# A decoder layer on one core: another order of the steps of three interleaved stages

## The chip, the cores and the metric

The kernel runs on one core of one Trainium2 chip. The metric is device microseconds of one execution, from a launch with all inputs in the chip's main memory to the output written back there. A lower time is better.

## What is computed

One layer of a decoder, for 16 independent batches of 256 tokens with 256 features: causal self-attention with 16 heads of 16 features and a linear position bias, cross-attention to a context of 120 tokens with 16 heads of 64 features, and a feed-forward part of three matrices, with a layer normalisation after each. Cut to what matters:

```
def attn(x):                       # 16 heads of 16
    scores = einsum('bhqd,bhkd->bhqk', q, k) * 16 ** -0.5 - slope * distance
    return softmax(where(causal, scores, -inf)) @ v  ->  @ Wo.T
def xattn(x, context):             # 16 heads of 64, 120 keys
    return softmax(q @ k.T / 8) @ v  ->  @ Wo + bo
def ffn(x):
    return tanh(x @ weight @ aux_weight1 @ aux_weight2 + bias)
x = layernorm(x + attn(x))
x = layernorm(x + xattn(x, ctx))
x = layernorm(x + ffn(x))
```

Everything is float32. The kernel multiplies the three feed-forward matrices into one, once.

## The kernel before, in words

Each of the five engines runs its own program. SyncE (SP) issues all DMAs, TensorE (PE) does the matrix products, VectorE (DVE), ScalarE (ACT) and GpSimd (POOL) do the rest. They meet by semaphores alone: each step of an engine raises that engine's counter for the stage, and another engine waits for a value of it. Nothing is scheduled by a planner. The order is one list of 49 names, `ORDER` (line 50), and PE, DVE, ACT and POOL all walk through the same list, each doing its own share of a step, or nothing. An engine works through its instructions strictly in this order, so a step that waits holds up all that stand behind it on its engine.

A name is a stage and a step. The stages work on different batches in one iteration, set by `OFFSET` (line 53): X projects q and k of batch i+2 (`X.x` splits the input into a high and a low part, `X.qk` multiplies); A is the self-attention of batch i+1; R (its output projection and normalisation) and B (cross-attention) work on batch i; S (cross output projection and normalisation) and C (feed-forward) on batch i-1. So an iteration of the list does one batch's worth of work, from six stages. `run_iterations` (line 260) writes out the iterations -2 to 1, runs 2 to 13 as a loop, and writes out 14 to 16; in the first and the last ones the stages without a batch are left out.

The steps, with the lines of PE's part:

- `A.n0` to `A.n5` (L481, masks L459): scores for the row maxima. DVE reduces each (`m0` to `m5`, L856). `A.mt` (L487) turns the maxima; ACT copies them to `shift` (L717), and SP writes that into one row of `q_st` by two small DMAs (`shift_row`, L324), for which `A.s0` waits.
- `A.s0` to `A.s5` (L501, masks L459): scores again, keys first, with the shift. ACT takes the exponentials (L730).
- `A.o0`, `A.o1` (L510, L514): values times exponentials. DVE transposes, inverts and multiplies (L863 to L881).
- `R.wo` (L434): output projection; DVE adds the residual and takes the statistics (L818 to L824), POOL the inverse root (L1039, L1041). `R.xn`: DVE normalises (L828).
- `B.cv0`, `B.cv1` (L434): values of the context, 512 columns each; `B.ck` (L434): keys. `B.x1t` (L554): transposes of the normalised input. `B.cq0`, `B.cq1` (L407): queries. Keys, queries and the transposed input are split by ACT (high part) and DVE (low part).
- `B.n0` to `B.n3` (L577), `B.mt` (L582), `B.s0` to `B.s3` (L592, L597): the same as in A, for 16 heads of 64. DVE reduces the maxima (L921), ACT copies the turned ones (L772) and takes the exponentials (L779).
- `B.o0` to `B.o3` (L612): outputs of four heads each. DVE transposes, inverts, transposes and multiplies (L927 to L940). `B.h0` to `B.h3`: ACT casts an output to its high part (L768), POOL subtracts for the low part (L1068).
- `S.wo` (L407, called at L626): cross output projection by 48 matmuls, waits for the low part of the third output. `S.xn`, `C.x2t` (L637), `C.ff` (L407, called at L644), `C.res`, `C.nrm`: normalisation, transposes, feed-forward with ACT's tanh (L790), residual, last normalisation. SP stores the result (L332).

The list also gives out the PSUM. There are two slots of two banks for A, X and R (`ps_A0`, `ps_A1`), and two for B, S and C (`ps_B0`, `ps_B1`). The steps of PE that need a slot take the two in turn, in the order of the list:

```
SLOTS_OF = {"A": "AXR", "B": "BSC"}
FILLS = {k: [s for s in ORDER if s[0] in v and s[2:] not in NO_FILL] for k, v in SLOTS_OF.items()}
...
return ps[pool][FILLS[pool].index(f"{st}.{fill}") % 2]
```

Before a step writes its slot, PE waits in `slot_free` (line 412) for the last reader of the step two places earlier in the same list (`LAST_READER`, line 59). So moving a name changes three things: its place in each engine's program, the slot that it and the steps behind it get, and whose result it waits for.

SP has a list of its own (`iteration`, line 373). In one iteration it stores the result of the batch two back, writes the shift row (after `A.mt`), loads the next context (after `B.cv1`), loads x, writes q and k of `X.qk` to scratch memory, and reads them back in the layout of `q_st` and `k_st`; `A.n0` and `A.n1` of the next iteration wait for the two halves.

Of the kernel before, what the change touches and what calls it, by code (L numbers as in the profile page):

```python
# [46 lines left out]

ORDER = ("A.n0 S.wo A.n1 R.wo S.xn A.n2 R.xn B.cv0 C.x2t A.v X.x A.n3 C.ff B.x1t C.res A.n4 B.ck B.cq0 A.n5 "  # L50
         "C.nrm B.cq1 A.mt B.n0 X.qk B.n1 A.s0 B.n2 A.s1 B.n3 A.s2 B.mt B.cv1 B.s0 A.o0 B.s1 A.s3 B.o0 A.s4 "
         "B.s2 B.h0 B.o1 A.s5 B.s3 B.h1 B.o2 B.o3 A.o1 B.h2 B.h3").split()
OFFSET = {"X": 2, "A": 1, "R": 0, "B": 0, "S": -1, "C": -1}
NO_FILL = ("xn", "res", "nrm", "x", "h0", "h1", "h2", "h3")
BY_BANK = ("ck", "cq0", "cq1", "qk")
SLOTS_OF = {"A": "AXR", "B": "BSC"}
FILLS = {k: [s for s in ORDER if s[0] in v and s[2:] not in NO_FILL] for k, v in SLOTS_OF.items()}

# [16 lines left out]
def steps_of(stage, parts=None):  # L75

    steps = [s[2:] for s in ORDER if s[0] == stage]
    if parts is None:
# [30 lines left out]
def build_layer(nc, xT, x, cT, wqT, wkT, wvT, woS, xwq, xwk, xwv, xwo, bo, fwT, fa1, fa2, fb,  # L109
# [3 lines left out]
    with ExitStack() as ctx:  # L113
# [146 lines left out]
        def run_iterations(eng, before={}, **stages):  # L260


            def iteration(i):
                for step in ORDER:
                    b = i + OFFSET[step[0]]
                    if not isinstance(i, int):
                        stages[step[0]](step[2:], b, True)
                    elif 0 <= b < NB:
                        stages[step[0]](step[2:], b, b > 0)
# [872 lines left out]
```

## Time and profile before

| what | value |
|---|---|
| time, median of 3 runs | 965.21 us (964.54 to 967.6) |
| the profiled execution's own time | 973.47 us |
| its span, first to last instruction | 971.6 us |
| PE busy | 869.9 us, 90% of the span, 9168 matmuls |
| PE weight loads (beside the matmuls) | 682.6 us, 70% |
| DVE busy | 632.2 us, 65% |
| ACT busy | 359.3 us, 37% |
| POOL busy | 173.8 us, 18% |
| mean granted clock of PE | 0.948 |

The profile was taken on one execution by the hardware. Busy time is the time in which at least one instruction of the engine ran; PE's matmuls overlap each other, so its busy time counts a stretch once. The granted clock is the share of PE's full speed that the chip let it have; 1.00 is the upper level, 2.4 GHz, and 0.50 the lower, 1.2 GHz. A timeline row gives the start in us from the span's start, the length, the engine, the line of the code, the operation with its output and its inputs, and in brackets the idle time of the engine just ahead of it, with what ended that.

### The profile page before, as it was taken

The page shows a single profiled execution, that of the slowest core. Times are in us where ns is not written, and L with a number is a line of the kernel's source. Part 1 is how long each engine was busy: PE and PEld are TensorE (multiplying, and loading weights), DVE is VectorE, ACT ScalarE, POOL GpSimd, SP SyncE. Part 2 cuts the span into 40 slices and gives each one's busy share as a digit, 9 for nine tenths or more (in the row PEclk, how much of TensorE's full clock was granted, in tenths as well). Part 3 has the DMA queues.
Part 4 walks back from the last instruction along what each step waited for, and adds up shares of the span by engine and source line. Part 5 has one row for each costly group of instructions (what it writes and reads, how often), then busy time and mean ns, then how long its engine had stood idle before and what let it go on. Part 6 is the DMA issues. An engine that isn't in the chain of part 4 may idle for free.

```text
span 971.6 us, 24029 instructions
## 1 busy us (share of the span) xinstructions
PE 869.9 (90%) x9168; PEld 682.6 (70%) x9168; DVE 632.2 (65%) x1182; ACT 359.3 (37%) x569; POOL 173.8 (18%) x198
## 2 busy tenths in 40 slices
PE   3478999999999999999999999999999999999874
PEld 3357677786868778786868778686868777775744
DVE  6326575676758676776758676775758676675542
ACT  2032424335252524344252524344252524334230
POOL 2001030212213030212213030212213030212111
PEclk9568898999999999999999999999999998998986
DMA  5640210304031220304030210303030210300000
GB/s 183 185 148 20 85 52 25 113 24 125 11 114 31 81 64 19 115 22 123 18 112 25 87 58 28 106 22 123 22 114 20 92 52 30 94 23 6 11 1 11
DMA packets 64304, 63.04 MB, mean 65 GB/s; under 512 B 9016, under 2 KB 60344, under 8 KB 63952
## 3 DMA queue, kind: packets, MB, share of 16 engines
q1 hardware_dynamic: 64272, 62.59, 20.8%
q8 instruction: 23, 0.38, 0.2%
q14 instruction: 9, 0.07, 0.0%
HBM read 41.31 MB, written 20.97 MB: 64 GB/s over the span
## 4 chain that ended last, share of the span: by engine, by line
issue 40%; PE 34%; DVE 14%; POOL 7%; ACT 2%; SPq 2%; DMA 1%; POOLq 0%; DVEq 0%; ACTq 0%
PE ps_B L407 15%; PE ps_B L434 6%; POOL cq_lo L1068 5%; PE ps_A L407 4%; DVE nmax L856 2%; DVE r L818 2%; PE ps_A L481 2%; PE ps_B L612 1%; DVE nmax_x L921 1%; PE ps_A L459 1%; SPq L320 1%; DVE h_f L967 1%; POOL rs L1041 1%; PE ps_B L637 1%; DVE mv L824 1%
## 5 line engine op out<-in xcount | busy, mean ns | idle before, releaser
L856 DVE TENSOR_REDUCE nmax<-ps_A 128x4 f32<-128x1024 f32 (+1 forms) x96 | 116.8, 1219 | 23.9 <-PE ps_A L459 21.6
L1068 POOL TENSOR_TENSOR cq_lo<-x,cq_hi 128x512 fp32r<-128x512 f32 x32 | 40.7, 1273 | 436.8 <-ACT cq_hi L768 436.8
L749 ACT COPY cv<-ps_B 120x512 f32<-120x512 f32 x32 | 18.8, 587 | 204.1 <-PE ps_B L434 204.1
L407 PE MATMUL ps_B<-w_xo_hi,cq_hi 128*128 128x256 f32 x256 | 74.5, 291 | 12.5 <-POOL cq_lo L1068 12.5
L863 DVE STREAM_TRANSPOSE turned<-ps_A 128x512 f32<-128x512 f32 x32 | 22.8, 712 | 95.6 <-PE ps_A L514 95.6
L779 ACT ACTIVATE p_x<-ps_B 120x1024 f32<-120x1024 f32 x64 | 65.5, 1025 | 40.9 <-PE ps_B L597 40.9
L612 PE MATMUL ps_B<-p_x,cv 120*32 120x256 f32 x1024 | 68.1, 383 | 12.1 <-DVE x L940 8.8
L459 PE MATMUL ps_A<-mask_b,ident_b 64*128 64x256 bf16 (+2 forms) x768 | 78.2, 282 | 0.0
L407 PE MATMUL ps_B<-x_hi,w_xq_hi 128*128 128x256 f32 x256 | 74.8, 292 | 0.0
L730 ACT ACTIVATE p_old<-ps_A 128x1024 f32<-128x1024 f32 x64 | 65.4, 1024 | 24.3 <-PE ps_A L459 24.2
L407 PE MATMUL ps_B<-w_xo_hi,cq_lo 128*128 128x256 f32 x256 | 72.7, 284 | 0.0
L407 PE MATMUL ps_B<-w_xo_lo,cq_hi 128*128 128x256 f32 x256 | 72.6, 284 | 0.0
L481 PE MATMUL ps_A<-k_st,q_st 50*128 50x256 f32 (+1 forms) x512 | 55.7, 318 | 18.3 <-DMA k_st<-scr_k_lo 13.0
L407 PE MATMUL ps_B<-x_hi,w_xq_lo 128*128 128x256 f32 x256 | 71.9, 281 | 0.0
L407 PE MATMUL ps_B<-x_lo,w_xq_hi 128*128 128x256 f32 x256 | 71.7, 280 | 0.0
L921 DVE TENSOR_REDUCE nmax_x<-ps_B 128x8 f32<-128x960 f32 x64 | 70.7, 1147 | 1.3 <-PE ps_B L577 1.3
L434 PE MATMUL ps_B<-w_xv,c_T 96*120 96x512 f32 x128 | 70.1, 674 | 0.0
L927 DVE STREAM_TRANSPOSE turned<-ps_B 128x256 f32<-128x256 f32 x64 | 28.5, 446 | 60.5 <-PE ps_B L612 60.5
L481 PEld LDWEIGHTS ps_A<-k_st,q_st 50*128 50x128 f32 x512 | 37.7, 195 | 39.2 <-issue 21.1
L407 PEld LDWEIGHTS ps_B<-w_xo_hi,cq_hi 128*128 128x128 f32 x256 | 49.5, 193 | 18.5 <-POOL cq_lo L1068 11.5
L764 ACT CAST cq_hi<-ps_B 128x512 fp32r<-128x512 f32 x64 | 37.6, 587 | 65.8 <-PE ps_B L407 65.8
L909 DVE TENSOR_TENSOR cq_lo<-ps_B,cq_hi 128x512 fp32r<-128x512 f32 x64 | 44.1, 690 | 27.3 <-ACT cq_hi L764 27.2
(140 smaller groups left out, 2217.5 us busy)
## 6 DMA issues: line engine op xcount, KB each, us to landing
q_st<-scr_q_hi SPq DMA_DIRECT2D x128, 64.0 KB, 2.1
k_st<-scr_k_hi SPq DMA_DIRECT2D x128, 64.0 KB, 2.1
x_T<-in_xT SPq DMA_DIRECT2D x16, 256.0 KB, 2.9
scr_q_hi<-q_hi SPq DMA_DIRECT2D x16, 256.0 KB, 3.1
scr_q_lo<-q_lo SPq DMA_DIRECT2D x16, 256.0 KB, 3.2
scr_k_hi<-k_hi SPq DMA_DIRECT2D x16, 256.0 KB, 3.4
scr_k_lo<-k_lo SPq DMA_DIRECT2D x16, 256.0 KB, 3.5
q_st<-scr_q_lo SPq DMA_DIRECT2D x64, 64.0 KB, 2.1
```

The lines of the kernel that those rows point to most:

```text
L407: mm = nc.tensor.matmul(dst, lhs(a, k), rhs(c, k), start=(first and n == 0), stop=(last and n == 3 * len(ks) - 1))
L434: mm = nc.tensor.matmul(dst, lhs(k), rhs(k), start=(first and k == ks[0]), stop=(last and k == ks[-1]))
L459: mm = nc.tensor.matmul(diag, ident_b[rows, part, :], mask_b[rows, which, part, 0:per, sub], start=False, stop=True, skip_group_check=True)
L481: nc.tensor.matmul(S[:, j, i * keys:(i + 1) * keys], q_st[rows, m, qt], k_st[rows, m, 0:keys], start=(i == 0), stop=True, skip_group_check ...
L612: mm = nc.tensor.matmul(dst, wt, p_x[0:NK, n % 2, 2 * (j % 2) + j // 2, :], start=True, stop=True, tile_position=(0, SLOT * j))
L730: nc.scalar.activation(dst, S[:].rearrange("p k c -> p (k c)"), ACT.Exp, scale=HD ** -0.5).then_inc(s, 1)
L764: nc.scalar.copy(cq[0][:, m:m + 2].rearrange("p m c -> p (m c)"), S[:, bank, :]).then_inc(s, 1)
L779: nc.scalar.activation(p_x[0:NK, n % 2].rearrange("p j c -> p (j c)"), S[0:NK].rearrange("p k c -> p (k c)"), ACT.Exp, scale=DX ** -0.5).t ...
L856: nc.vector.tensor_reduce(dst, src, AX.X, ALU.max, negate=True).then_inc(s, 1)
L909: nc.vector.tensor_tensor(lo, S[:, bank, :], hi.bitcast(F32), ALU.subtract).then_inc(s, 1)
L921: nc.vector.tensor_reduce(nmax_x[:, t, 8 * half_:8 * half_ + 8].rearrange("p (i j) -> p j i", j=2), S[:, :, 0:4 * NK].rearrange("p j (i c) ...
L1068: nc.gpsimd.tensor_tensor(lo, o_raw[n % 2][:], hi.bitcast(F32), ALU.subtract).then_inc(sems["pool_b"], 1)
```

## The change

Only the list is changed. The same 49 names stand in it, in another order, and nothing else in the code differs:

```diff
-ORDER = ("A.n0 S.wo A.n1 R.wo S.xn A.n2 R.xn B.cv0 C.x2t A.v X.x A.n3 C.ff B.x1t C.res A.n4 B.ck B.cq0 A.n5 "
-         "C.nrm B.cq1 A.mt B.n0 X.qk B.n1 A.s0 B.n2 A.s1 B.n3 A.s2 B.mt B.cv1 B.s0 A.o0 B.s1 A.s3 B.o0 A.s4 "
-         "B.s2 B.h0 B.o1 A.s5 B.s3 B.h1 B.o2 B.o3 A.o1 B.h2 B.h3").split()
+ORDER = ("A.n0 S.wo R.wo S.xn A.n1 B.cv0 C.x2t R.xn A.v C.ff A.n2 A.n3 X.x C.res B.x1t B.ck A.n4 A.n5 C.nrm B.cq0 "
+         "A.mt B.cq1 B.n0 A.s0 A.s1 B.n1 A.s2 B.n2 B.n3 X.qk B.cv1 B.mt A.o0 B.s0 B.s1 A.s3 B.o0 B.o1 B.h0 A.s4 B.s2 "
+         "B.h1 A.s5 B.s3 B.o2 B.h2 B.o3 A.o1 B.h3").split()
```

The programs of SP and POOL come out the same, instruction for instruction. Those of PE, DVE and ACT hold the same instructions as before, in another order. At three places the prediction looks closely.

The first is DVE from the last self-attention maxima (`nmax`, L856) to the low parts of q and k (L838); the cross maxima (`nmax_x`, L921) are B.n0 to B.n3. Before:

```order
L856 TENSOR_REDUCE nmax<-ps_A0 128x2x2
L902 TENSOR_TENSOR ck_lo<-ps_B1,ck_hi 128x480 x2
L909 TENSOR_TENSOR cq_lo<-ps_B0,cq_hi 128x512 x2
L856 TENSOR_REDUCE nmax<-ps_A1 128x2x2
L828 TENSOR_SCALAR h_f<-r2,mv2,rs2 128x256 x2
L909 TENSOR_TENSOR cq_lo<-ps_B1,cq_hi 128x512 x2
L921 TENSOR_REDUCE nmax_x<-ps_B0 128x2x4
L838 TENSOR_TENSOR q_lo<-ps_A1,q_hi 128x512
L838 TENSOR_TENSOR k_lo<-ps_A1,k_hi 128x512
L921 TENSOR_REDUCE nmax_x<-ps_B1 128x2x4
L921 TENSOR_REDUCE nmax_x<-ps_B0 128x2x4
L921 TENSOR_REDUCE nmax_x<-ps_B1 128x2x4
```

With the change:

```order
L856 TENSOR_REDUCE nmax<-ps_A0 128x2x2
L856 TENSOR_REDUCE nmax<-ps_A1 128x2x2
L828 TENSOR_SCALAR h_f<-r2,mv2,rs2 128x256 x2
L909 TENSOR_TENSOR cq_lo<-ps_B0,cq_hi 128x512 x2
L909 TENSOR_TENSOR cq_lo<-ps_B1,cq_hi 128x512 x2
L921 TENSOR_REDUCE nmax_x<-ps_B0 128x2x4
L921 TENSOR_REDUCE nmax_x<-ps_B1 128x2x4
L921 TENSOR_REDUCE nmax_x<-ps_B0 128x2x4
L921 TENSOR_REDUCE nmax_x<-ps_B1 128x2x4
L838 TENSOR_TENSOR q_lo<-ps_A0,q_hi 128x512
L838 TENSOR_TENSOR k_lo<-ps_A0,k_hi 128x512
```

All four cross maxima now come in a row, ahead of the low parts of q and k; the last two maxima of A stand together, and the last normalisation (`h_f`, L828) comes ahead of the low parts of the queries.

The second is DVE at the first two cross outputs, B.o0 and the beginning of B.o1 (the number behind `ps_B` is the slot). Before:

```order
L927 STREAM_TRANSPOSE turned<-ps_B0 128x256
L929 RECIPROCAL rec<-turned 128x8
L932 STREAM_TRANSPOSE den<-rec 128x256
L940 TENSOR_TENSOR x2<-ps_B0,den 128x512
L927 STREAM_TRANSPOSE turned<-ps_B0 128x256
```

With the change:

```order
L927 STREAM_TRANSPOSE turned<-ps_B0 128x256
L929 RECIPROCAL rec<-turned 128x8
L932 STREAM_TRANSPOSE den<-rec 128x256
L940 TENSOR_TENSOR x2<-ps_B0,den 128x512
L927 STREAM_TRANSPOSE turned<-ps_B1 128x256
```

The second output is read from the slot `ps_B1` instead of `ps_B0`, where the first one lies.

The third is ACT from the exponential of B.s0 to the end of an iteration; `p_x` is an exponential of B, `p_old` and `p_new` are of A, and the casts to `cq_hi` are the high parts of the outputs B.o0 to B.o3. Before:

```order
L779 ACTIVATE p_x<-ps_B0 120x1024
L779 ACTIVATE p_x<-ps_B1 120x1024
L730 ACTIVATE p_old<-ps_A0 128x1024
L730 ACTIVATE p_old<-ps_A1 128x1024
L779 ACTIVATE p_x<-ps_B1 120x1024
L768 CAST cq_hi<-x2 128x512
L730 ACTIVATE p_new<-ps_A0 128x1024
L779 ACTIVATE p_x<-ps_B1 120x1024
L768 CAST cq_hi<-h_f 128x512
L768 CAST cq_hi<-x2 128x512
L768 CAST cq_hi<-h_f 128x512
```

With the change:

```order
L779 ACTIVATE p_x<-ps_B0 120x1024
L779 ACTIVATE p_x<-ps_B1 120x1024
L730 ACTIVATE p_old<-ps_A0 128x1024
L768 CAST cq_hi<-x2 128x512
L730 ACTIVATE p_old<-ps_A1 128x1024
L779 ACTIVATE p_x<-ps_B0 120x1024
L768 CAST cq_hi<-h_f 128x512
L730 ACTIVATE p_new<-ps_A0 128x1024
L779 ACTIVATE p_x<-ps_B1 120x1024
L768 CAST cq_hi<-x2 128x512
L768 CAST cq_hi<-h_f 128x512
```

The cast of the first output now stands ahead of the second exponential of A in this stretch, and that of the second output ahead of the last two; the third cross exponential reads `ps_B0` instead of `ps_B1`.

## Rows read from the trace of the kernel before

**Rows 1.** The page, part 1: busy time, share, instructions of each engine.
```profile
PE 869.9 (90%) x9168; PEld 682.6 (70%) x9168; DVE 632.2 (65%) x1182; ACT 359.3 (37%) x569; POOL 173.8 (18%) x198
```

**Rows 2.** Timeline of POOL (start, us, line, operation): low part of a third output.
```profile
126.69 1.27 POOL L1068 TENSOR_TENSOR cq_lo<-x,cq_hi 128x512 fp32r<-128x512 f32 x1 [1.41 <-ACT cq_hi L768]
...
184.14 1.27 POOL L1068 TENSOR_TENSOR cq_lo<-x,cq_hi 128x512 fp32r<-128x512 f32 x1 [1.40 <-ACT cq_hi L768]
...
782.57 1.27 POOL L1068 TENSOR_TENSOR cq_lo<-x,cq_hi 128x512 fp32r<-128x512 f32 x1 [1.41 <-ACT cq_hi L768]
...
840.09 1.27 POOL L1068 TENSOR_TENSOR cq_lo<-x,cq_hi 128x512 fp32r<-128x512 f32 x1 [1.42 <-ACT cq_hi L768]
...
895.42 1.27 POOL L1068 TENSOR_TENSOR cq_lo<-x,cq_hi 128x512 fp32r<-128x512 f32 x1 [1.41 <-ACT cq_hi L768]
```

**Rows 3.** Timeline of PE: the five waits of one iteration, idle time in brackets.
```profile
457.60 0.39 PE L407 MATMUL ps_B<-w_xo_hi,cq_hi 128*128 128x256 f32 x1 [0.59 <-POOL cq_lo L1068]
...
466.58 0.39 PE L481 MATMUL ps_A<-k_st,q_st 50*128 50x256 f32 x2 [0.26 <-DVE nmax L856]
...
491.00 0.44 PE L577 MATMUL ps_B<-ck_hi,cq_hi 64*128 64x120 f32 x4 [0.38 <-DVE nmax_x L921]
...
493.12 0.39 PE L582 MATMUL ps_B<-ident,nmax_x 128*16 128x128 f32 x2 [0.68 <-DVE nmax_x L921]
...
502.86 0.42 PE L612 MATMUL ps_B<-p_x,cv 120*32 120x256 f32 x4 [0.53 <-DVE x L940]
```

**Rows 4.** Stretches: length, busy PE, PEld, DVE, ACT, POOL, granted clock, DMA share, GB/s.
```profile
165.00:170.00 5.00, 5.00 (x31) 2.63 (x33) 0.00 (x0) 1.49 (x2) 0.00 (x0) 0.50 0.27 57
...
820.00:825.00 5.00, 5.00 (x21) 2.41 (x19) 0.00 (x0) 1.31 (x3) 0.00 (x0) 0.50 0.09 26
```

**Rows 5.** Timeline of PE: first matmul of X.qk, the step behind it, B.cv1.
```profile
485.42 0.39 PE L407 MATMUL ps_A<-x_hi,w_q_hi 128*128 128x256 f32 x1
...
488.46 0.32 PE L577 MATMUL ps_B<-ck_hi,cq_hi 64*128 64x120 f32 x2
...
493.35 1.88 PE L434 MATMUL ps_B<-w_xv,c_T 96*120 96x512 f32 x4
```

**Rows 6.** Timeline of DVE: the last three cross maxima together.
```profile
489.80 3.27 DVE L921 TENSOR_REDUCE nmax_x<-ps_B 128x8 f32<-128x960 f32 x3
```

**Rows 7.** Timeline of PE, last attention batch: A.mt, then A.s0 behind the shift row.
```profile
868.21 0.38 PE L487 MATMUL ps_A<-ident,nmax 128*16 128x128 f32 x2
...
872.01 0.50 PE L501 MATMUL ps_A<-q_st,k_st 51*128 51x256 f32 x4 [1.58 <-DMA q_st<-shift]
```

**Rows 8.** Timeline of DVE: first and last operation of output B.o1.
```profile
450.03 0.45 DVE L927 STREAM_TRANSPOSE turned<-ps_B 128x256 f32<-128x256 f32 x1 [1.62 <-PE ps_B L612]
...
451.23 0.69 DVE L940 TENSOR_TENSOR h_f<-ps_B,den 128x512 f32<-128x512 f32 x1
```

**Rows 9.** The page, part 5: the exponentials of the cross part.
```profile
L779 ACT ACTIVATE p_x<-ps_B 120x1024 f32<-120x1024 f32 x64 | 65.5, 1025 | 40.9 <-PE ps_B L597 40.9
```

**Rows 10.** Timeline of ACT: the cast of a cross output to its high part.
```profile
448.97 0.61 ACT L768 CAST cq_hi<-x 128x512 fp32r<-128x512 f32 x1
```

**Rows 11.** Timeline of PE: starts of B.s2, A.s5, B.s3, B.o2, B.o3.
```profile
446.75 0.36 PE L592 MATMUL ps_B<-cq_hi,ck_hi 64*120 64x256 f32 x2
...
449.89 0.66 PE L501 MATMUL ps_A<-q_st,k_st 51*128 51x128 f32 x8
...
450.55 0.47 PE L592 MATMUL ps_B<-cq_hi,ck_hi 64*120 64x256 f32 x2
...
451.98 1.07 PE L612 MATMUL ps_B<-p_x,cv 120*32 120x256 f32 x16
...
453.30 1.05 PE L612 MATMUL ps_B<-p_x,cv 120*32 120x256 f32 x16
```

## The prediction, before the kernel ran

> **What bounds the kernel now.** I read the page first. TensorE (PE) is busy 869.9 of 971.6 us [rows 1], so only its idle time and its clock can give anything back. Then the timeline of POOL: the low part of the third cross output is made once per batch, just ahead of S.wo, and its starts give the period. From 184.14 to 782.57 lie 11 periods, 54.40 us each; the two beside them are longer, 57.45 (126.69 to 184.14) and 57.52 (782.57 to 840.09); the one with the last attention batch takes 55.33 [rows 2]. So the time is some 13 periods and two ends.
>
> Then PE's timeline inside a period. It has five waits: S.wo 0.59 for POOL, A.n2 0.26 for a maximum, B.n3 0.38 and B.mt 0.68 for maxima, B.o1 0.53 for the output before it [rows 3]; together 2.44. A wait costs a little more than its idle time: the 24 matmuls of X.qk run from 485.42 to 488.46, 0.127 apart, while the first is shown as 0.39 long [rows 5], so without a wait a step starts up to 0.26 before the shown end of the one ahead. I take 0.12 per wait, 0.6 for five, and get 3.0 us per period as the most that an order can win.
>
> Last, the clock by stretches. Behind B.mt in the two long periods it stands at 0.50, the lower level (1.2 GHz), in 165 to 170 and in 820 to 825, with PE shown busy all through [rows 4]. What PE did before was the pair of waits at B.n3 and B.mt. A fall costs 57.45 - 54.40 = 3.05 and 57.52 - 54.40 = 3.12 us; the eleven periods with the same two waits had none.
>
> **Maxima between projections.** No instruction is added or removed on any engine; the same tiles are computed, and SP's and POOL's programs stay as they are. B.n0 to B.n3 now come ahead of X.qk, and B.cv1 ahead of B.mt. Three cross maxima in a row take DVE 3.27 us [rows 6], 1.09 each, and B.mt needs the last of four. PE now runs X.qk (488.46 - 485.42 = 3.04) and B.cv1 (1.88, both [rows 5]) between B.n3 and B.mt: 4.9 us of cover for at most two reductions left, 2.2 us. So 0.38 and 0.68 go. DVE then does the low parts of q and k after the maxima; X.qk ends about 1.9 us before PE has finished B.cv1, and SP waits for B.cv1 before it writes q and k anyway, so their DMAs move by nothing. What comes late instead: A.s0, A.s1 and A.s2 now stand closer, and A.s2 takes the slot that the exponential of A.s0 must free. B.n1, A.s0, B.n2 and A.s1 run from 488.46 to where the wait of B.n3 began, 491.00 - 0.38 = 490.62 [rows 3, 5], 0.54 each. A.s1 and B.n1, 1.08, so cover the 1.03 of that exponential [rows 9] but for its pick-up on both sides: 0.1 of wait, and as much at B.n1. X.qk after A.s2 costs nothing.
>
> **First two outputs on different slots.** B.o1 no longer writes where B.o0's result is still being read, so its 0.53 goes. DVE takes 1.9 us per output (450.03 to 451.23 + 0.69, [rows 8]). Now B.s2 and B.s3 take the slots of B.o0 and B.o1: B.o1 (1.32 as B.o2, 451.98 to 453.30) and A.s4 (0.66 at most, as A.s5) cover the first output's 1.9 [rows 11] but for some 0.2, and B.s3 waits 0.05.
>
> Then ACT. Its queue in the tail becomes cast, exp, exp, cast, exp, exp, where the first cast waits for B.o0's result, and the exponential of A.s4, although its scores are there earlier, stands behind it. Two casts of 0.61 [rows 10] and four exponentials of 1.025 [rows 9] are 5.3 us until the exponential that B.o3 reads; overlaps of 0.1 between neighbours make it 5.1. PE's work in that time is B.s2, A.s5, B.s3, B.o2. From [rows 3, 11]: B.s2 runs from 446.75 until the wait of B.o1 began (502.86 - 0.53, a period of 54.40 earlier: 447.93), 1.18; A.s5 0.66 (449.89 to 450.55); B.s3 1.43 at most, 1.15 without the end of its wait for a slot; B.o2 1.32 (451.98 to 453.30): 4.35 in all. B.o3 so waits about 0.75: between 0, if the casts hide, and 1.3, with one cast more.
>
> **S.wo.** Now it starts 5.62 after B.o2 (451.98 to 457.60, [rows 3, 11]), and that is the chain through DVE, ACT and POOL. With the new 0.75 ahead of B.o3, PE itself takes 6.0 from B.o2 to S.wo, and the chain is ready 0.4 earlier. The 0.59 of S.wo has thus moved to B.o3 rather than gone.
>
> **Output projections first.** R.wo directly behind S.wo gives A.n1 time until its slot is read: the 0.26 at A.n2 goes. In return DVE does R's statistics before S's normalisation, and C.x2t and C.ff come near their operands: ties, 0.1 taken, 0 to 0.3 possible (as A.n2's wait now). The tanh ahead of the cast in X.x, and C.res ahead of B.x1t's low part, cost nothing, since B.cq0 comes over 4 us later; if that cover were gone, at most the 1.8 us of those statistics.
>
> **Sum.** Per period, old waits 3.04, new ones 0.75 + 0.25 + 0.2 + 0.1 = 1.3, difference 1.74; I take 1.6, with 0.14 off for ties, so 52.8 us; bounds 1.0 and 2.4. Thirteen periods: 20.8 (13 to 31). The last attention batch has no X.qk, so 54.40 - 3.04 = 51.4 would be due in place of 55.33: 3.97 too much, of which 1.58 is the wait for the shift row [rows 7]; A.mt ahead of B.cq1 takes that and part of the rest, 3.0 (0 to 4.0). The iteration ahead of the thirteen, which has no S and no C yet, gains as one period does, 1.6 (0 to 3.2); the last nothing. Falls of the clock: both gone would be 6.2, none 0; since the three timed runs lie 3.06 apart, one fall's price, they hardly have the same number, and I take one, 3.1. In all 20.8 + 3.0 + 1.6 + 3.1 = 28.5. The profiled execution's own 973.47 becomes 945.0. It lies 8.26 above the median 965.21; I take the same 28.5 off the median: **936.7 us**.
>
> **Rivals.**
> Late rows (0.13): the shift row becomes the new wait. From A.mt's start to A.s0 it takes 872.01 - 868.21 = 3.80 [rows 7]. The new cover is A.mt 0.23 (493.12 to 493.35, [rows 3, 5]), B.cq1 with 24 matmuls like X.qk 3.04, and B.n0 0.54: 3.81, a tie. If the store of the output that now goes out just before delays it by half of the 1.58 once seen, 0.8 x 13 = 10.4 are lost: 947.1. Against it: the row's transfers are small, and the store is issued before A.mt.
>
> Clock (0.08), the side of slower: the new waits lie close together in the tail, and if the clock falls behind B.o3 in each iteration, 14 x 3.1 = 43.4 is paid and no fall is saved: 965.2 - 25.4 + 43.4 = 983.2. It decides from 9 falls (25.4 / 3.1 = 8.2). For it: two falls came behind waits of 0.38 and 0.68. Against: eleven periods had those, and the tail's 0.53 and 0.59, without one. The Trainium skill, "TensorE: Matmul & The Clock Gate", section "A second HAM failure mode: psum-queue depth-cycling", speaks for this rival: short idles between groups of matmuls that cycle through PSUM banks can make the clock swing between its levels. By that rule the new slots would give 983.2; the eleven periods above disagree, the two long ones agree.
>
> The tail alone bounds (0.04), so that the change does not do what it says: time won ahead of A.o0 would be waited for at S.wo again. Price 0: 965. Against it: the chain there hangs on B.o2, which moves along with PE.
>
> **How the numbers follow.** My forecast has 0.75, late rows 0.13, clock 0.08, no change 0.04. The range 924 to 952 reaches from 2.4 per period with ends and nearly all falls won (965.2 - 31 - 6 - 4) to 1.0 per period and nothing else (965.2 - 13); it takes in late rows, and leaves out the other two rivals and 0.08 of the forecast's edges. This kernel's measurement can tell about 0.3%, 3 us: faster 0.88, same 0.04, slower 0.08.
>
> **What would show it.** Right: periods near 52.8; no idle at B.n3, B.mt and B.o1; 0.6 to 0.9 at B.o3 put down to ACT's exponential; S.wo without wait; no stretch at 0.50 behind B.mt. Late rows: idle at A.s0, released by a DMA. Clock: stretches at 0.50 in the tail. I am wrong if periods stay above 54 or the idle time of PE per period is over 2 us.

## The result and the profile after

The changed kernel takes **924.42 us** (median of four runs, 919.86 to 926.25); the kernel before, run beside it, 966.4 (964.54 to 971.36). The ratio is 0.952, 95% interval 0.9481 to 0.9559: 42 us faster, where 28.5 were forecast. The time lies at the lower end of the range, 924.

The two executions that were profiled, one of each kernel (the profiled pair), lie further apart, 971.6 against 924.4 us of span, 47.2. Part 1 of the page of the changed kernel (busy time, share, instructions), to be held against [rows 1]:

```profile
PE 847.1 (92%) x9168; PEld 685.9 (74%) x9168; DVE 635.8 (69%) x1182; ACT 351.1 (38%) x569; POOL 173.8 (19%) x198
```

The instructions are the same, yet PE's busy time is 22.8 us shorter: more went than idle time. The timeline of POOL (start, length, engine, line, operation, idle time ahead) has the low part of the third cross output once per batch, as in [rows 2]:

```profile
118.61 1.27 POOL L1068 TENSOR_TENSOR cq_lo<-x,cq_hi 128x512 fp32r<-128x512 f32 x1 [2.82 <-ACT cq_hi L768]
170.29 1.27 POOL L1068 TENSOR_TENSOR cq_lo<-x,cq_hi 128x512 fp32r<-128x512 f32 x1 [2.82 <-ACT cq_hi L768]
...
792.55 1.27 POOL L1068 TENSOR_TENSOR cq_lo<-x,cq_hi 128x512 fp32r<-128x512 f32 x1 [2.91 <-ACT cq_hi L768]
842.16 1.27 POOL L1068 TENSOR_TENSOR cq_lo<-x,cq_hi 128x512 fp32r<-128x512 f32 x1 [2.81 <-ACT cq_hi L768]
898.77 1.27 POOL L1068 TENSOR_TENSOR cq_lo<-x,cq_hi 128x512 fp32r<-128x512 f32 x1 [2.99 <-ACT cq_hi L768]
```

Thirteen periods take 792.55 - 118.61 = 673.94 us, 51.84 each, none longer than 52.0. Before they took 840.09 - 126.69 = 713.40 [rows 2]: eleven of 54.40 and two of about 57.5. The two kernels thus differ as follows:

| stretch of the profiled pair | difference, us |
|---|---|
| up to the first third output | 126.69 - 118.61 = 8.08 won |
| 13 periods | 713.40 - 673.94 = 39.46 won |
| 14th period, the last attention batch | 55.33 - 49.61 = 5.72 won |
| 15th period | 49.48 - 56.61 = 7.13 lost |
| from the last third output to the end | (971.6 - 944.90) - (924.4 - 898.77) = 1.1 won |

The 39.46 are 13 x 2.54 (54.40 less about 51.86), 33.0, and two falls of the clock that did not come, 6.4.

In one of these periods PE waits twice, in place of the five waits of [rows 3]. From PE's timeline, with B.n0 and A.s0, then the first two outputs:

```profile
454.43 0.38 PE L487 MATMUL ps_A<-ident,nmax 128*16 128x128 f32 x2
...
458.35 0.51 PE L501 MATMUL ps_A<-q_st,k_st 51*128 51x256 f32 x4
...
460.16 0.66 PE L501 MATMUL ps_A<-q_st,k_st 51*128 51x128 f32 x8 [0.31 <-ACT p_old L730]
...
470.87 1.07 PE L612 MATMUL ps_B<-p_x,cv 120*32 120x256 f32 x16
...
472.19 1.05 PE L612 MATMUL ps_B<-p_x,cv 120*32 120x256 f32 x16
...
479.31 1.07 PE L612 MATMUL ps_B<-p_x,cv 120*32 120x256 f32 x16 [0.50 <-ACT p_x L779]
```

The rows at 460.16 (A.s2, for the exponential that frees its slot) and 479.31 (B.o3, for its exponential) are the two waits, 0.81 together instead of 2.44. B.o0 and B.o1 (470.87, 472.19) follow each other with no idle time. A.s0 (458.35) shows none in its bracket, yet the shift row is late: the weight load of the same step, in the timeline of PEld, waits for it,

```profile
458.35 0.30 PEld L501 LDWEIGHTS ps_A<-q_st,k_st 51*128 51x128 f32 x4 [0.26 <-DMA q_st<-shift]
```

and so, by 0.26 to 0.28, in 11 of the 13 periods, 2.9 us in all.

The loss in the 15th period is the clock. The stretches (length, busy PE, PEld, DVE, ACT, POOL, granted clock, DMA share, GB/s), one from a steady period and one from the 15th:

```profile
463.00:468.00 5.00, 5.00 (x48) 3.39 (x50) 2.21 (x3) 2.35 (x5) 0.00 (x0) 1.00 0.01 1
...
855.00:860.00 5.00, 4.12 (x18) 3.82 (x19) 2.03 (x4) 0.47 (x2) 1.29 (x1) 0.52 0.00 0
```

The first holds B.cv1 and B.mt, where the clock stood at 0.50 in the long periods of [rows 4]; here it is 1.00. The second is late, where there is little left to fill PE's gaps. It follows two waits of PE 2.1 us apart, at C.x2t and C.ff:

```profile
853.76 0.63 PE L637 MATMUL ps_B<-ident,x 128*128 128x128 f32 x4 [0.89 <-DVE x L828]
855.88 0.55 PE L407 MATMUL ps_B<-w_f_hi,x_hi 128*128 128x256 f32 x1 [1.49 <-DVE x_lo L960]
```

The kernel before has the same two waits in its own 15th period, at 907.01 and 909.13, and its clock stays at 1.00 behind them:

```profile
910.00:915.00 5.00, 4.66 (x41) 4.42 (x40) 2.96 (x8) 1.66 (x3) 0.00 (x0) 1.00 0.00 0
```

In all, the 15th period of the changed kernel has some 24 us at 0.50, that of the kernel before some 7.

### The profile page after: what moved, and what is told of

Its sections match the earlier page's. It is cut to its first block, busy times and chain, and to the rows that moved or that the text cites. A ratio compares the mean times of both kernels' runs of the same rounds, so it can differ in the third digit from the quotient of the medians.

```text
span 924.4 us, 24030 instructions
## 1 busy us (share of the span) xinstructions
PE 847.1 (92%) x9168; PEld 685.9 (74%) x9168; DVE 635.8 (69%) x1182; ACT 351.1 (38%) x569; POOL 173.8 (19%) x198
## 4 chain that ended last, share of the span: by engine, by line
PE 62%; DVE 16%; ACT 7%; issue 7%; SPq 3%; DMA 3%; POOL 0%; DVEq 0%; ACTq 0%; POOLq 0%
PE ps_B L407 17%; PE ps_B L434 9%; PE ps_A L407 8%; DVE nmax L856 5%; PE ps_B L612 5%; PE ps_A L510 3%; PE ps_B L592 3%; ACT p_old L730 3%; PE ps_A L434 3%; PE ps_A L459 3%; PE ps_A L481 3%; PE ps_A L501 3%; DMA q_st<-shift 3%; ACT p_x L779 2%; PE ps_B L577 2%
## 5 line engine op out<-in xcount | busy, mean ns | idle before, releaser
L856 DVE TENSOR_REDUCE nmax<-ps_A 128x4 f32<-128x1024 f32 (+1 forms) x96 | 113.9, 1215 | 17.2 <-PE ps_A L459 15.0
L921 DVE TENSOR_REDUCE nmax_x<-ps_B 128x8 f32<-128x960 f32 x64 | 70.8, 1149 | 6.8 <-PE ps_B L577 6.8
L434 PE MATMUL ps_B<-w_xv,c_T 96*120 96x512 f32 x128 | 63.1, 616 | 1.2 <-DVE nmax_x L921 1.2
L434 PE MATMUL ps_B<-c_T,w_xk 96*128 96x120 f32 x512 | 63.1, 284 | 0.0
L434 PEld LDWEIGHTS ps_B<-c_T,w_xk 96*128 96x128 f32 x512 | 61.7, 201 | 0.3 <-DVE h_f L967 0.3
L501 PE MATMUL ps_A<-q_st,k_st 51*128 51x128 f32 (+1 forms) x512 | 50.1, 299 | 12.1 <-ACT p_old L730 4.9
```

Of the source, the lines that this page charges most:

```text
L434: mm = nc.tensor.matmul(dst, lhs(k), rhs(k), start=(first and k == ks[0]), stop=(last and k == ks[-1]))
L501: nc.tensor.matmul(S[:, j, i * nq:(i + 1) * nq], k_st[rows, m, keys], q_st[rows, m, qs], start=(i == 0), stop=True, skip_group_check=True)
L856: nc.vector.tensor_reduce(dst, src, AX.X, ALU.max, negate=True).then_inc(s, 1)
L921: nc.vector.tensor_reduce(nmax_x[:, t, 8 * half_:8 * half_ + 8].rearrange("p (i j) -> p j i", j=2), S[:, :, 0:4 * NK].rearrange("p j (i c) ...
```

## The experiments

"Short" is the most frequent length of a period; a long one is over it by 1.7 us or more. Each ratio is against runs of the kernel before on the same chip; their medians were 966.4, 970.48 (e1 to e4), 969.91 (e5 to e7) and 967.6 (e8, e9). The waits are those of one short period (of a long one in e9). The fourth column is the start of the first third output.

| kernel | time, us | ratio (95%) | first third output | short | PE's waits | long, of 13 |
|---|---|---|---|---|---|---|
| before | 966.4 | | 126.69 | 54.40 | five, 2.44 | 2 |
| after | 924.42 | 0.952 (0.948 to 0.956) | 118.61 | 51.87 | two, 0.81 | 0 |
| e1, maxima alone | 941.83 | 0.972 (0.966 to 0.978) | 123.11 | 52.98 | four, 1.59 | 0 |
| e2, outputs alone | 965.99 | 0.995 (0.992 to 0.998) | 122.46 | 53.85 | five, 1.98 | 4 |
| e3, projections alone | 958.26 | 0.990 (0.986 to 0.993) | 116.44 | 53.62 | four, 2.18 | 3 |
| e4, after, A.n2 ahead of C.ff | 919.78 | 0.949 (0.943 to 0.955) | 119.71 | 51.73 | two, 0.76 | 0 |
| e5, e4 with a later cast | 919.58 | 0.948 (0.944 to 0.952) | 121.89 | 51.68 | two, 0.67 | 0 |
| e6, e5 with S.wo's wait split | 910.96 | 0.940 (0.937 to 0.942) | 123.51 | 51.20 | one, 0.28 | 0 |
| e7, after without the maxima | 963.59 | 0.992 (0.989 to 0.996) | 119.84 | 53.09 | four, 1.74 | 8 |
| e8, e7 with B.cv1 ahead of B.mt | 931.2 | 0.962 (0.952 to 0.972) | 120.47 | 52.17 | two, 0.87 | 0 |
| e9, e7 with B.mt ahead of A.s2 | 1002.07 | 1.035 (1.024 to 1.046) | 120.74 | none | four, 2.53 | 13 |

The diffs show the stretch of the list in which names change place.

**e1_maxima: the middle part of the change alone, on the kernel before.**

```diff
-B.ck B.cq0 A.n5 C.nrm B.cq1 A.mt B.n0 X.qk B.n1 A.s0 B.n2 A.s1 B.n3 A.s2 B.mt B.cv1 B.s0 A.o0
+B.ck A.n5 C.nrm B.cq0 A.mt B.cq1 B.n0 A.s0 A.s1 B.n1 A.s2 B.n2 B.n3 X.qk B.cv1 B.mt A.o0 B.s0
```

> The order before with the middle part alone changed: A.s0 to B.n3 ahead of X.qk, B.cv1 ahead of B.mt, A.mt ahead of B.cq1, A.o0 ahead of B.s0; for A.mt's sake A.n5 comes ahead of B.cq0. The waits at B.n3 and B.mt (0.38 and 0.68 idle) should go, and one of 0.31 at A.s2 come, as in the whole change. Theory 1, a wait of PE costs its idle time and 0.2 more each: period 54.40 - 1.06 - 0.4 + 0.31 + 0.2 = 53.45. Theory 2, a wait costs its idle time and the rest of the gain is from other places: 53.65. If the clock falls of the kernel before hang on the pair of waits at B.n3 and B.mt, no period is longer by 3 here; if falls come by chance, one to three are.

Measured: 941.83 us (941.03 to 942.72). The waits at B.n3 and B.mt are gone, S.wo's, A.n2's and B.o1's are there, and A.s2 has a new one of 0.27. The period is 52.98, and none is long.

**e2_outputs: the tail alone, on the kernel before.**

```diff
-B.o0 A.s4 B.s2 B.h0 B.o1 A.s5 B.s3 B.h1 B.o2 B.o3 A.o1 B.h2 B.h3
+B.o0 B.o1 B.h0 A.s4 B.s2 B.h1 A.s5 B.s3 B.o2 B.h2 B.o3 A.o1 B.h3
```

> The order before with its tail alone changed: B.o1 directly behind B.o0, so B.o0 and B.o1 take the two slots and B.s2, B.s3 follow them. The wait at B.o1 (0.53) goes, that of S.wo (0.59) moves to B.o3 (about 0.5, for ACT's exponential), those at A.n2, B.n3 and B.mt stay. Theory 1 (idle and 0.2 per wait; one wait fewer, 0.62 less idle): period 53.6. Theory 2 (idle alone): 53.8. The two waits ahead of the clock falls are still there, so if the falls hang on them, one to three periods of the fourteen are longer by about 3.

Measured: 965.99 us (961.39 to 968.98). The waits at S.wo and B.o1 are gone, a new one of 0.49 at B.o3 and one of 0.17 at B.s2 have come. The period is 53.85, and four of thirteen are long.

**e3_projections: the first part alone, on the kernel before.**

```diff
-A.n0 S.wo A.n1 R.wo S.xn A.n2 R.xn B.cv0 C.x2t A.v X.x A.n3 C.ff B.x1t C.res A.n4 B.ck B.cq0 A.n5 C.nrm B.cq1 A.mt
+A.n0 S.wo R.wo S.xn A.n1 B.cv0 C.x2t R.xn A.v C.ff A.n2 A.n3 X.x C.res B.x1t B.ck A.n4 A.n5 C.nrm B.cq0 B.cq1 A.mt
```

> The order before with its first part alone changed: R.wo directly behind S.wo, A.n2 with A.n3 and A.n4 with A.n5. The wait at A.n2 (0.26) goes, the other four stay. Theory 1: period 54.40 - 0.26 - 0.2 = 53.95, and 0.1 to 0.2 less if pairs of the same step save time; theory 2: 54.15. The clock falls stay, one to three of about 3. The first batches, ahead of the first low part of a third output, took 8.1 less in the whole change: if R.wo early is the reason, most of that shows here; if the end of a clock fall is, under half.

Measured: 958.26 us (953.56 to 964.79), and only A.n2's wait is gone. Of the three parts, the maxima take 54.40 - 52.98 = 1.42 off the period, the outputs 0.55, the projections 0.78; together 2.75, and the whole change 2.53. The parts nearly add up, so no part lives by another's cover. In time they don't look so even, since the long periods come on top: e1 has none, e2 has four and e3 three, where the kernel before has two. Those of e2 and e3 give back part of what their short periods win.

The projections won most against what was reckoned. Step by step on PE (start of a step to start of the next, one period of each kernel), e3 against before: R.wo with the wait behind it 2.25, now 1.82; A.n2 and A.n3, apart, 0.62 each, together 1.08; A.n4 and A.n5 0.62 and 0.61, together 1.08; B.cq0 and B.cq1 3.02 and 2.95, together 5.79; S.wo with its wait 5.80, now 5.71; against that A.v, C.ff and B.ck 0.07 to 0.09 longer each, B.x1t 0.03 shorter. From A.mt on the steps agree within 0.02. So beside the idle time of 0.26 some 0.5 was won where PE goes from one step to the next. PE's timeline of e3 shows R.wo with A.n1 behind it, and the pair A.n2, A.n3, which is 455.74 - 455.25 = 0.49 apart where one such step took 0.62:

```profile
446.94 1.89 PE L434 MATMUL ps_A<-w_o,o_s 128*128 128x256 f32 x8
...
448.76 0.66 PE L481 MATMUL ps_A<-k_st,q_st 50*128 50x128 f32 x8
...
455.25 0.50 PE L481 MATMUL ps_A<-k_st,q_st 50*128 50x256 f32 x4
...
455.74 0.48 PE L481 MATMUL ps_A<-k_st,q_st 50*128 50x256 f32 x4
```

**e4_split_pair: the changed kernel, with that pair taken apart again.**

```diff
-A.v C.ff A.n2 A.n3
+A.v A.n2 C.ff A.n3
```

> The changed order with A.n2 moved ahead of C.ff, so that A.n2 and A.n3 no longer stand together and A.v and C.ff neither. No wait of PE should come or go by it. If each change between products of 50 rows and of 128 rows costs PE about 0.1, the period grows from 51.86 to about 52.05; if such changes are free, it stays at 51.86 or falls by up to 0.1. In time 0 to 2.7 us slower than the change, no falls of the clock in the thirteen periods.

Measured: the period became 0.13 shorter, not longer. Step by step against the changed kernel, A.n2 and A.n3 take 0.61 + 0.62 instead of 1.10, as the price of the switch says, but A.v is 0.07 shorter, and B.n0, ahead of A.s0, takes 0.58 instead of 0.78. The price of the switch is real and small, 0.06 here; what decides is the 0.20 ahead of A.s0. From A.mt to A.s0 it is 458.35 - 454.43 = 3.92 in the changed kernel and 458.69 - 454.96 = 3.73 in e4: the tie with the shift row that the prediction named as a rival, and here a price of some 0.2: in the changed kernel the weight load of A.s0 waits 0.26 for the row; in e4, and in e1 with the same middle part, it waits in no period. ACT's copy to the shift tile ends at 455.47 in the changed kernel and at 456.00 in e4; SP issues the shift row at 455.68 and 456.02, 0.21 and 0.02 later. Ahead of it SP issues the store of the result, which takes it from 455.12 to 455.53 and from 455.36 to 455.77: past the end of the copy in the one, well before it in the other. That the store causes the 0.2 is thus likely, but no run moved the store alone.

**e5_late_cast: e4, with the second cast of ACT behind the last two exponentials.** It should take the wait of B.o3 away, and tell whether S.wo then waits in its place.

```diff
-B.s2 B.h1 A.s5 B.s3 B.o2
+B.s2 A.s5 B.s3 B.h1 B.o2
```

> Based on the order of the run with A.n2 ahead of C.ff (period 51.73): ACT's cast of the second cross output is moved behind the exponential that B.o3 waits for, which then ends about 0.55 earlier. Theory 1: ACT's queue bounds the tail, the 0.49 at B.o3 goes and the period falls by 0.5 to 0.7, to 51.0 to 51.2. Theory 2: the chain from B.o2 over DVE, ACT and POOL to S.wo, 5.62 long, stands right behind; PE would come to S.wo 0.45 too early, wait there, and the period stays within 0.15 of 51.73.

**e6_split_wait: e5, and S.wo no longer waits for the third output before it starts on the first two.**

```diff
-for ks, ready in ((range(0, 6), "o_lo2"), (range(6, 8), "o_lo3")):
+for ks, ready in ((range(0, 4), "o_lo1"), (range(4, 6), "o_lo2"), (range(6, 8), "o_lo3")):
```

> As the run with the late cast, and S.wo's first 24 products wait for the low part of the second output instead of the third, the next 12 for the third. If theory 2 holds for the late cast alone (the wait moves to S.wo), here it is gone too: PE waits at A.s2 alone, 0.27, and the period is 51.0 to 51.2. If PE still waits in the tail, something else ends there, and the period stays above 51.4. No falls of the clock in the thirteen periods; time about 8 us below the run with A.n2 ahead of C.ff.

Measured in e5: the period moved by 0.05 only, 51.73 to 51.68. PE's timeline shows why, with B.o2, B.o3 and S.wo:

```profile
375.96 1.07 PE L612 MATMUL ps_B<-p_x,cv 120*32 120x256 f32 x16
...
377.44 1.07 PE L612 MATMUL ps_B<-p_x,cv 120*32 120x256 f32 x16
...
381.58 0.39 PE L407 MATMUL ps_B<-w_xo_hi,cq_hi 128*128 128x256 f32 x1 [0.40 <-POOL cq_lo L1068]
```

B.o3 waits no more, and S.wo waits 0.40: the wait moved. S.wo starts 381.58 - 375.96 = 5.62 after B.o2, as in the kernel before [rows 3, 11]: that is the chain through DVE, ACT and POOL, and it is no shorter when PE comes to its end earlier. In e6 the wait is gone as well. POOL's timeline has the third low part, which is ready only at 379.85 + 1.27 = 381.12,

```profile
379.85 1.27 POOL L1068 TENSOR_TENSOR cq_lo<-x,cq_hi 128x512 fp32r<-128x512 f32 x1 [1.09 <-ACT cq_hi L768]
```

and PE starts S.wo 0.41 before that, and waits in this period only at A.s2:

```profile
380.71 0.39 PE L407 MATMUL ps_B<-w_xo_hi,cq_hi 128*128 128x256 f32 x1
...
409.61 0.66 PE L501 MATMUL ps_A<-q_st,k_st 51*128 51x128 f32 x8 [0.28 <-ACT p_old L730]
```

The period falls by 0.48, the 15th by 1.80 and what follows the last third output by 2.5, for at the end nothing else fills PE while the outputs are made ready. At 910.96 us e6 is the fastest kernel of the study, 13.5 us below the changed one.

**e7_no_maxima: the changed kernel with the middle of the list as it was.**

```diff
-B.cq0 A.mt B.cq1 B.n0 A.s0 A.s1 B.n1 A.s2 B.n2 B.n3 X.qk B.cv1 B.mt A.o0 B.s0 B.s1
+B.cq0 B.cq1 A.mt B.n0 X.qk B.n1 A.s0 B.n2 A.s1 B.n3 A.s2 B.mt B.cv1 B.s0 A.o0 B.s1
```

> The whole change without its middle part: X.qk, the cross maxima, B.mt and B.cv1 stand as before, output projections and cross outputs as in the change. If the parts add up, the period is 54.40 - 0.55 - 0.78 = 53.07, with the waits at B.n3 (0.38) and B.mt (0.68) back. If the clock falls hang on these two waits, one to four of the thirteen periods are longer by 1.7 or 3; if another part had removed them, none is.

Measured: the short period is 53.09, 1.31 less than before, which alone is worth 13 x 1.31 = 17 us. But eight of the thirteen are long, two by 1.7 and six by 3.1 us, every second one from the third on. Little of the gain is left: 963.59 us. PE's timeline in a long period, with B.n3, B.mt and B.cv1,

```profile
372.82 0.66 PE L577 MATMUL ps_B<-ck_hi,cq_hi 64*128 64x120 f32 x8 [0.38 <-DVE nmax_x L921]
...
374.95 0.60 PE L582 MATMUL ps_B<-ident,nmax_x 128*16 128x128 f32 x2 [0.68 <-DVE nmax_x L921]
375.34 3.62 PE L434 MATMUL ps_B<-w_xv,c_T 96*120 96x512 f32 x4
```

and the stretch that begins with B.cv1 (columns as above):

```profile
375.00:380.00 5.00, 5.00 (x16) 2.35 (x18) 0.00 (x0) 1.64 (x4) 0.00 (x0) 0.50 0.00 0
```

The waits are the same 0.38 and 0.68 as in [rows 3], and behind them the clock is at the lower level: B.cv1 takes 3.62 instead of 1.88 [rows 5].

**e8_one_wait and e9_long_wait: e7 with the wait at B.mt covered, and with it made longer.** In e8 B.cv1 goes ahead of B.mt (and A.o0 ahead of B.s0, as in the change); in e9 B.mt stands directly behind B.n3.

```diff
-A.s2 B.mt B.cv1 B.s0 A.o0 B.s1
+A.s2 B.cv1 B.mt A.o0 B.s0 B.s1
```

> The kernel e7 (the change without its middle part) with B.cv1 ahead of B.mt: the wait of 0.68 us at B.mt should be covered, the wait of 0.38 at B.n3 stays where it is. In e7, 8 of the 13 steady periods were longer by 1.7 or 3.1 us, each with the clock at 0.50 behind B.mt. Theory 1, the clock falls only behind the two waits together: a short period of 53.10 - 0.68 - 0.2 = 52.2 us, no long period among the 13, time about 963.6 - 13 x 0.9 - 22 = 930. Theory 2, one short wait for a maximum is enough: the same short period, but several long ones, time about 950. Theory 3, the falls have nothing to do with these waits and come from the place of X.qk and B.cv1 in the list: falls as in e7, about 8, time about 952.

```diff
-B.n3 A.s2 B.mt B.cv1
+B.n3 B.mt A.s2 B.cv1
```

> The kernel e7 with B.mt directly behind B.n3, ahead of A.s2: nothing is left out, the wait at B.mt grows from 0.68 by about the 1.6 us of A.s2 to about 2.3 us, that at B.n3 stays 0.38. If the waits bring the falls (theories 1 and 2), a longer one must bring more: at least 11 of the 13 periods long, each by 1.7 to 3.1 us over a short period of about 54.7, time about 963.6 + 13 x 1.6 + 3 x 3 = 993. If the falls have nothing to do with the waits (theory 3): about 8 long periods as in e7, time about 984. If the clock falls only at a certain spacing of waits, fewer than 8 long periods, below 984.

Measured: e8 has no long period, e9 has thirteen. B.n3 in PE's timeline of e8, still with its 0.38, and the stretch behind it:

```profile
415.38 0.66 PE L577 MATMUL ps_B<-ck_hi,cq_hi 64*128 64x120 f32 x8 [0.38 <-DVE nmax_x L921]
```

```profile
418.00:423.00 5.00, 5.00 (x80) 3.54 (x82) 2.43 (x6) 2.62 (x5) 0.00 (x0) 1.00 0.52 164
```

The same two places of e9, where B.mt waits 1.47 (2.3 were expected), and the stretch behind it:

```profile
438.75 0.66 PE L577 MATMUL ps_B<-ck_hi,cq_hi 64*128 64x120 f32 x8 [0.38 <-DVE nmax_x L921]
440.89 0.39 PE L582 MATMUL ps_B<-ident,nmax_x 128*16 128x128 f32 x2 [1.47 <-DVE nmax_x L921]
```

```profile
441.00:446.00 5.00, 5.00 (x18) 1.73 (x16) 0.00 (x0) 1.75 (x3) 0.00 (x0) 0.58 0.00 0
```

The 0.38 alone brings no fall here, with the 0.68 behind it there are eight, and with a longer second wait there is one in every period. What the 0.68 does without the 0.38 ahead of it, no run shows. One name moved, with A.o0 beside it, so takes e7 from 963.59 to 931.2. The thirteen periods account for all of it in the profiled pair: 712.12 in e7 and 678.27 in e8, 33.85 less, of which 13 x 0.92 = 12 is the short period and 22 are the eight falls.

## Why the prediction was right or wrong

The direction and most of the mechanism were right; the step that failed is the sum. Its largest term, the gain of a period, was put at 1.6 and measures 2.54 us; within it the part "Output projections first" was put at 0.28 and measures 0.78 alone (e3). The iteration ahead (1.6, measured 8.1) and the falls of the clock (3.1, measured 6.4) were too small as well. That the time still came out inside the range, at 924, is luck: the sum had no term for the 15th period, and that lost 7.1. In terms of the profiled pair, whose difference is 47.2:

| term | predicted, us | measured, us |
|---|---|---|
| 13 periods | 13 x 1.6 = 20.8 | 13 x 2.54 = 33.0 |
| falls of the clock in them | 3.1 | 6.4 |
| iteration ahead | 1.6 | 8.1 |
| last attention batch | 3.0 | 5.7 |
| 15th period and end | 0 | -7.1 + 1.1 = -6.0 |

**Maxima between projections.** Right: B.n3 and B.mt wait no more. Of the new waits, A.s2's was reckoned 0.1 with as much at B.n1; it measures 0.31, and B.n1's does not show in the brackets. e1 gives the part 1.42, e7 against the changed kernel 53.09 - 51.87 = 1.22; by the steps of the sum it was 0.38 + 0.68 + 2 x 0.12 - 0.2 = 1.1.

**First two outputs.** Right in kind: B.o1's wait went, S.wo's moved to B.o3. The size at B.o3 was 0.75 and is 0.50. ACT's timeline of the changed kernel has the six operations in the order that was forecast:

```profile
474.36 0.62 ACT L768 CAST cq_hi<-x 128x512 fp32r<-128x512 f32 x1 [1.87 <-DVE x L940]
474.89 1.02 ACT L730 ACTIVATE p_old<-ps_A 128x1024 f32<-128x1024 f32 x1
475.80 1.02 ACT L779 ACTIVATE p_x<-ps_B 120x1024 f32<-120x1024 f32 x1
476.71 0.62 ACT L768 CAST cq_hi<-h_f 128x512 fp32r<-128x512 f32 x1
477.22 1.04 ACT L730 ACTIVATE p_new<-ps_A 128x1024 f32<-128x1024 f32 x1
478.13 1.03 ACT L779 ACTIVATE p_x<-ps_B 120x1024 f32<-120x1024 f32 x1
```

They overlap by about 0.1 at each of five joints, and end 4.80 after the first began. The prediction took 5.1, although its own overlap of 0.1 at five joints would have brought its 5.3 to 4.8; less PE's 4.35 that is a wait of 0.45, near the 0.50 measured. (Two slips beside it move nothing: PE's four terms add up to 4.31, and from B.o2 to S.wo its rows give 5.62 - 0.59 + 0.75 = 5.8, not 6.0.) Of the 0.25 for the slots of B.s2 and B.s3, e2 has 0.17 at B.s2, and the changed kernel shows none in its brackets. So the part brings 0.55 where 0.53 + 0.59 + 2 x 0.12 - 0.75 - 0.25 = 0.36 were reckoned.

**Output projections first: here the sum of a period failed most.** Reckoned were 0.26 + 0.12 - 0.1 = 0.28, measured 0.78 (e3). The ties at C.x2t and C.ff, 0.1, did not show, and the term left out what steps next to others of their kind save. "I take 0.12 per wait" was short too: at R.wo and A.n2 an idle time of 0.26 was worth 0.43.

**The period in all.** From the predicted 1.6 to 2.54: the new waits measure 0.81 instead of 1.3 (0.5), the 0.14 taken off for ties was not needed, and the steps' own time gave some 0.3 more.

**Clock.** "They hardly have the same number, and I take one" was the wrong way to count: the question was whether the pair of waits at B.n3 and B.mt stays. Without it (the changed kernel, e1, e4, e5, e6, e8) none of 78 periods is long; with it (before, e2, e3, e7) 17 of 52 are, and with the longer one (e9) 13 of 13. Both falls of the profiled execution had to go.

The ends of the same traces have more such pairs, each some two us apart. In the 14th period six kernels (before, e2, e3, e7, e8, e9) wait 0.59 or 0.60 at B.n0 and 1.58 at A.s0, and all six have the clock at 0.50 behind them; the other five wait 0.30 and 0.81, and only e4 has it. In the 15th all eleven wait 0.89 and 1.49 at C.x2t and C.ff, and five (the changed kernel, e1, e3, e8, e9) have it. A single wait at S.wo, of 0.67 to 1.50 us, with no other within 5 us, is followed by no fall in seven places. So a pair makes a fall possible, not certain, and the length of one wait does not decide; what does, in each case, stays open.

**The iteration ahead** was reckoned as one period's gain. It gained more: PE's timeline of the kernel before has A.n1 waiting for its keys, and R.wo stuck behind it,

```profile
75.03 1.00 PE L481 MATMUL ps_A<-k_st,q_st 50*128 50x128 f32 x8 [2.88 <-DMA k_st<-scr_k_lo]
...
77.46 3.78 PE L434 MATMUL ps_A<-w_o,o_s 128*128 128x256 f32 x8 [0.77 <-DVE nmax L856]
```

while that of the changed kernel does R.wo first:

```profile
73.65 3.63 PE L434 MATMUL ps_A<-w_o,o_s 128*128 128x256 f32 x8 [1.08 <-DVE odd L878]
```

DVE's low part of the cross output weights, which both kernels make once at this point, starts at 73.78 before and at 73.97 after; against it R.wo has moved from +3.68 to -0.32, 4.0 us, and e3, with the projections alone, has it at -0.33. The clock differs as well. The kernel before has a fall that the changed one has not, and rises later out of an earlier one; two stretches of the kernel before, then one of the changed kernel:

```profile
77.00:82.00 5.00, 4.54 (x14) 3.19 (x16) 2.23 (x3) 0.00 (x0) 0.00 (x0) 0.50 0.01 2
107.00:112.00 5.00, 5.00 (x20) 2.39 (x18) 0.00 (x0) 1.12 (x3) 0.00 (x0) 0.50 0.17 33
```

```profile
77.00:82.00 5.00, 4.63 (x32) 2.92 (x30) 4.06 (x9) 0.59 (x1) 1.63 (x3) 1.00 0.21 52
```

How the 8.1 divides between the two is not shown. e1, with R.wo late (+4.72) and no fall behind 82, has 3.6 of it; e3, with R.wo early and no fall, has 10.25, more than the whole change, so the two reasons weighed ahead of that run are not told apart. The prediction never looked at what PE waits for in this iteration.

**The last attention batch** (the 14th period) was reckoned at 3.0 and won 5.7. In the kernel before the wait for the shift row [rows 7] is the second of a pair, and the clock falls behind it,

```profile
875.00:880.00 5.00, 5.00 (x14) 1.87 (x12) 0.35 (x1) 2.10 (x4) 0.00 (x0) 0.50 0.00 0
```

which the prediction did not see: it had the 1.58 in its sum and no fall. In the changed kernel both waits are gone, with 0.30 and 0.81 in their place, and the clock stays at 1.00 (825 to 830).

**The 15th period** was not in the sum. Its 7.1 us of loss is no work of the new order in itself: e4, with one name moved, has 50.1 there, e5 and e6 50.1 and 48.3. The four timed runs of the changed kernel spread by 6.4 us, the profiled one being the longest, and those of e4 by 1.0. The pair of waits ahead of it stands in every kernel and was followed by a fall in five of eleven; nothing was tried there.

**Rivals.** Late rows: this one came true in part. A.mt to A.s0 takes 3.92 where 3.81 of cover were forecast, the weight load of A.s0 waits 0.26 for the row, and e4 puts the price near 0.2 per period, a quarter of the 0.8 that the rival was given. Clock falling in the tail: no period of the changed kernel shows it; e8, with a 0.38 at B.n3 and a 0.49 at B.o3 far from it, has none either. The Trainium skill, "TensorE: Matmul & The Clock Gate", section "A second HAM failure mode: psum-queue depth-cycling", was cited for this rival. The runs bear out that short idle times can make the clock fall, and not that the new slots matter: e2 has the new slots and four falls, e1 the old ones and none, and the changed kernel the new ones and none. Every kernel here takes its slots in turn, so what a kernel without that would do is not shown. No change at all: out, since S.wo does not wait for what was won earlier.

## What to carry to other kernels

In a kernel bound by PE, look first at the pairs of short waits that stand near each other, and put a covering step between a producer and the second of them: here that one move was worth 32 us, two thirds of it through the clock. After an edit, count the long periods as well as the short one, or a real gain of 17 us reads as no change. When a wait moves along a chain instead of going (B.o3 to S.wo), let the consumer begin with the parts that are ready.

## What the runs showed of the hardware

- The granted clock went to its lower level (1.2 GHz) behind idle times of PE of 0.38 and 0.68 us some two microseconds apart, in 17 of 52 periods, at a price of 1.7 to 3.1 us; behind 0.38 and 1.47 in 13 of 13; behind the 0.38 alone in none of 13; behind 0.59 and 1.58 in the 14th period in 6 of 6 kernels, behind 0.89 and 1.49 in the 15th in 5 of 11. Other waits of 0.26 to 0.59 in the thirteen periods, up to four in one (e1), brought none, nor did single ones of 0.67 to 1.50 at S.wo. In e7 the falls come in every second period; why, no run shows.
- Two neighbouring steps of A's maxima took 1.08 where they took 0.62 each apart, and two query projections 5.79 where they took 5.97. It is small per place, and in e4 0.06 of it was left in the balance.
- Taking a wait away won more than its shown idle time: 0.43 for 0.26 at A.n2, where another step follows R.wo as well; from e5 to e6, 0.48 for 0.40 at S.wo. And a wait can stand in the weight load alone: 0.26 at A.s0, with no bracket on the matmul.
